# Layer 0 attention: the scaling of the probabilities goes from GpSimd to DVE

**Profiler page.** One profiled execution on the slowest core, in us unless ns is written; L12 is line 12 of the kernel. 1 busy time (PEld: TensorE's weight loads), 2 busy tenths in 40 slices (PEclk: granted clock), 3 DMA queues, 4 the chain that ended last, 5 costly groups with the idle time before them and its releaser, 6 DMA issues. The chain is left out here.

```text
span 1723.7 us, 30194 instructions
## 1 busy us (share of the span) xinstructions
PE 1475.5 (86%) x9952; PEld 721.9 (42%) x9955; DVE 1083.7 (63%) x2501; ACT 905.4 (53%) x1904; POOL 596.0 (35%) x527
## 2 busy tenths in 40 slices
PE   6886999999988729999374899999999998729998
PEld 3333444444437716666241233333333333617776
DVE  8814555555543546676495999999999990611111
ACT  3352777777750003333021599999999998202221
POOL 7532999999971433333420000000000000431111
PEclk9987999999998859999686699999999999859999
DMA  6335222224509112111523000000000000422441
GB/s 224 121 125 168 85 85 84 84 85 141 144 2 342 51 65 59 53 57 37 174 62 87 18 2 17 18 18 2 18 18 2 1 2 7 175 102 85 142 151 59
DMA packets 95976, 136.71 MB, mean 79 GB/s; under 512 B 15695, under 2 KB 73942, under 8 KB 95454
## 3 DMA queue, kind: packets, MB, share of 16 engines
q1 hardware_dynamic: 89438, 121.11, 22.3%
q0 software_dynamic: 6400, 13.83, 2.3%
HBM read 78.96 MB, written 60.47 MB: 81 GB/s over the span
## 5 line engine op out<-in xcount | busy, mean ns | idle before, releaser
L2164 ACT ACTIVATE prob<-psum 128x512 f32<-128x512 f32 (+1 forms) x832 | 444.9, 595 | 83.8 <-PE psum L2254 71.3
L2202 DVE TENSOR_REDUCE mx<-psum 128x2 f32<-128x802 f32 x512 | 470.4, 985 | 23.1 <-PE psum L2238 22.0
L849 POOL TENSOR_SCALAR attention_room<-attention_room 128x416 f32<-128x416 f32 x256 | 333.5, 1323 | 61.7 <-DVE attention_room L883 61.7
L2268 PE MATMUL psum<-prob,big 128*32 128x256 f32 (+1 forms) x3328 | 266.4, 393 | 4.6 <-ACT accs L2158 4.6
L890 DVE CUSTOM_DVE_ANT_0 mask_area<-psum,mask_area 128x416 f32<-128x416 f32 x256 | 140.3, 586 | 123.2 <-PE psum L930 123.2
L2238 PE MATMUL psum<-k,q 48*128 48x401 f16 x1024 | 184.3, 355 | 31.6 <-DVE mx L2202 15.6
L2348 POOL IOTA x_and_y<- 128x16 f32 x1 | 0.2, 161 | 559.4 <-POOLq L2127 559.4
L859 ACT ACTIVATE attention_room<-mask_area,attention_room 128x416 f32<-128x416 f32 x256 | 162.1, 637 | 21.2 <-DVE attention_room L890 21.2
L2254 PE MATMUL psum<-q,k 49*128 49x512 f16 (+1 forms) x832 | 167.4, 387 | 0.0
L868 ACT COPY mask_area<-psum 128x512 f32<-128x512 f32 (+1 forms) x128 | 95.4, 745 | 91.6 <-PE psum L946 80.1
L915 PE MATMUL psum<-mask_area,attention_room 128*64 128x512 f32 (+1 forms) x512 | 139.0, 623 | 1.0 <-DVE big L877 1.0
(11 more groups left out here) (268 smaller groups left out, 2062.0 us busy)
## 6 DMA issues: line engine op xcount, KB each, us to landing
xbuf_d<-zeros SPq DMA_DIRECT2D x8, 2064.0 KB, 10.4
big<-in_w SPq DMA_DIRECT2D x16, 1024.0 KB, 9.3
w<-in_w SPq DMA_DIRECT2D x2, 4096.0 KB, 23.6
xbuf_d<-zeros SPq DMA_DIRECT2D x1, 6168.0 KB, 29.5
rows<-xbuf_d SPq DMA_DIRECT2D x8, 771.0 KB, 4.7
rows<-xbuf_d SPq DMA_DIRECT2D x40, 129.0 KB, 2.1
qh_d<-high SPq DMA_DIRECT2D x8, 512.0 KB, 2.7
ql_d<-low SPq DMA_DIRECT2D x8, 512.0 KB, 3.6
```

The source lines that it names most:

```text
L849: nc.gpsimd.tensor_scalar(prob[u % TLAG][:, h, :], prob[u % TLAG][:, h, :], recip[:, u % TLAG, h:h + 1], None, ALU.mult).then_inc(scaled, 1)
L2164: nc.scalar.activation(prob[0:r, i % NP, :], psum[0:r, SCORE + i % SCORE_PLACES, :], ACT.Exp, scale=DK1 ** -0.5).then_inc(exp_done, 1)
L2202: V.tensor_reduce(out, psum[:, place(n):place(n) + G0, 0:MAX_BLOCK], AX.X, ALU.max).then_inc(max_free, 1)
L2268: mm = T.matmul(psum[s * VW:(s + 1) * VW, ACC, cols], vS[0:r, t, h * VW:(h + 1) * VW], prob[0:r, (n * SUB + s) % NP, cols], start=(t == 0 ...
```

**Old kernel.**

- median of 3 runs: 1724.25 us
- profiled execution: 1725.46 us, span 1723.7 us
- granted TensorE clock, whole span: 0.925
- PE busy: 1475.5 us (86%)
- DVE busy: 1083.7 us (63%)
- ACT busy: 905.4 us (53%)
- GpSimd (POOL) busy: 596.0 us (35%)

**Reference program.**

```python
q = (layernorm(x) @ W_Q)   # 16 heads of 64, 2048 queries
k, v = ctx @ W_K, ctx @ W_V  # 1601 keys, of which a mask leaves some
scores = einsum('bhsd,bhtd->bhst', q, k) / 8
scores = where(mask, -1e9, scores)
attn = softmax(scores, axis=-1)
out = einsum('bhst,bhtd->bhsd', attn, v)   # then @ W_O
```

**Change tried.** GpSimd's loop is removed. DVE, right behind the reciprocal of a position, waits for it and multiplies the probabilities of both heads by it. DVE's wait for an earlier scaling goes, since both are now in its own list. Buffers, lags and all other waits are as they were.

```diff
     def gpsimd(pool):
-        for u in range(POSITIONS):
-            pool.wait_ge(recip_ready, u + 1)
-            for h in range(G0):
-                nc.gpsimd.tensor_scalar(prob[u % TLAG][:, h, :], prob[u % TLAG][:, h, :], recip[:, u % TLAG, h:h + 1], None, ALU.mult).then_inc(scaled, 1)
+        pass
...
                 dve.wait_ge(exp_done, (u + 1) * G0)
-                if u >= TLAG:
-                    dve.wait_ge(scaled, (u - TLAG + 1) * G0)
                 V.reciprocal(recip[:, u % TLAG, :], total[:, u % TLAG, :]).then_inc(recip_ready, 1)
+                dve.wait_ge(recip_ready, u + 1)
+                for h in range(G0):
+                    V.tensor_scalar(prob[u % TLAG][:, h, :], prob[u % TLAG][:, h, :], recip[:, u % TLAG, h:h + 1], None, ALU.mult).then_inc(scaled, 1)
```

**After the run.** Run time went down by 1.3%.

The changed kernel takes 1702.28 us (median of 4 runs, 1701.5 to 1703.09), against 1724.32 us for the kernel before (4 runs). The ratio is 0.9873, with a 95% interval from 0.9862 to 0.9885: 22 us less. The profiled execution took 1702.03 us, its span 1700.3 us, at a mean granted clock of 0.929.

A forecast was written before the change was run, and what follows sets the result against it. GpSimd was taken to bound the stage at 2.69 us a position, then PE and DVE together at likeliest 2.57; 0.12 x 128 = 15 us off 1724.32 us, the rest untouched, gave 1709 us, range 1698 to 1721.

The forecast's parts named there:

- GpSimd set the pace before: In the changed stage, GpSimd's two multiplications take 2.65 us a position, so a position costs about 2.69 us.
- PE and DVE together would set the new pace, at 2.50 to 2.60 us, likeliest 2.57: In the changed stage, PE and DVE would both limit a position once GpSimd's 2.65 us was gone.
- DVE would need 2.55 us a position: DVE's present 1.52 us a position, plus 0.98 us for two multiplications and about 0.05 us of waiting.
- A gain of 0.12 x 128 = 15 us: Saving per position times the stage's 128 positions, with the rest of the kernel untouched.
- a product of pace and count: The stage before the change, priced as about 2.69 us a position over 128 positions: 344 us.
- The way to a slower kernel: Multiplications of 0.65 us make DVE need 2.87 us a position; stage grows 23 us, to about 1747; slower: chance 0.10.

**Why the prediction was right, and what was mis-sized.**

The forecast was 1709 us, with a range of 1698 to 1721; measured were 1702.28 us, against 1724.32 before. The main cause: GpSimd's two multiplications held every position to 2.69 us, and with them on DVE, PE's own work sets the pace, at 2.556 us.

*GpSimd set the pace before.* Right, and the main cause. Its two multiplications took 2 x 1.324 us of the 2.69 us of a position, and it was busy for 48.27 of 50 us. With one of the two given to DVE, and the other left on GpSimd with its hand-over, the kernel took 1702.29 us, the same as with both on DVE. So the gain comes from halving or removing GpSimd's sum, not from dropping the hand-over to a third engine.

*PE and DVE together would set the new pace, at 2.50 to 2.60 us, likeliest 2.57.* The size was nearly right (2.55), the "together" was not: PE sets it alone. With DVE's multiplications left out altogether the kernel took 1700.87 us, at an unchanged pace; with one third of the score products left out, a cut on PE alone, it fell to 1682.74 us.

*DVE would need 2.55 us a position.* Too much. With one multiplication more, DVE was the limit at 2.63 us, and that multiplication moved the next start by 0.35 us, which leaves about 2.28 us for the changed kernel. I priced a multiplication at 0.49 us, between the shown lengths for 256 and 512 elements with two per-row operands; with one operand it shows 0.434 us (whether the second operand makes the difference was not tried), and the next starts 0.35 us after it, since neighbours overlap. Two multiplications at 0.35 in place of 0.49 us are 0.28 us, the whole of the error. It cost nothing, as DVE was not the limit; that the wrong 2.55 us fell on PE's own 2.556 was luck.

*A gain of 0.12 x 128 = 15 us.* This is the term that was mis-sized: 22 us were measured. A steady position gained 0.13 to 0.14 us (2.69 to 2.556), over the 127 steps from the first transposes to the last 17 us, 2 us more than forecast. The rest is the two ends of the stage, which a product of pace and count leaves out: it gave 344 us for a stage that took 356.0. From the first scoring to the first transposes 1.7 us were saved (6.3 to 4.6), and from the last transposes to the last block copy 1.6 us (8.2 to 6.6), since a multiplication on GpSimd takes 0.9 us longer, and the first and the last position have to pass through two of them. In between, the 127 steps took 322.2 us (341.5 before) where 127 x 2.556 gives 324.6: the first and last few steps are shorter, down to 1.7 us. At the start and the end PE has less to do in a step, and it seems to use that now, while GpSimd's work was the same at every position. That is 2.4 us more; 17 + 1.7 + 1.6 + 2.4 is 22.7, and the stage gained 22.6. The parts were read from the traces, not tested by runs of their own.

*The way to a slower kernel: a multiplication of 0.65 us, if lying in SBUF gains nothing.* It did not happen: 0.434 us. In this stage of the kernel before, DVE's copies out of PSUM take 552 ns for 384 elements and 691 for 512, 1.09 ns for each further element; its multiplications from SBUF in other stages take 406 ns for 256 and 537 for 512, 0.51 ns for each further element. The Trainium skill, "VectorE: DVE Perf Modes", section "Mode 2×_2P — use both read ports for one tensor", says that a single-source float32 operation from SBUF to SBUF delivers two results a cycle and one that reads PSUM does not. These rows agree: the multiplications take half the time for an element.

*What the prediction did not see.* It took the two engines to be independent. With GpSimd kept as busy as before, on tiles that nobody waits for, DVE's multiplications rose from 434 to 587 ns in the mean, DVE became the limit at 2.60 us a position, and the kernel took 1710.45 us, some 7 us more than the changed one. So about a third of the gain depends on GpSimd's silence when the whole multiplication goes to DVE. The Trainium skill, "SBUF — State Buffer", section "SBUF: two separate sides", says that a DVE instruction in a two-port mode and a GpSimd instruction exclude each other, the later one waiting for the whole of the other. That they hold each other up agrees; that it lasts for the whole does not. GpSimd was busy without a break at 1407 ns an instruction, the first of DVE's two multiplications of a position was not held up even when it started 0.43 us into an instruction of GpSimd's that took 1.32 us, and the longest of the second ones took 786 ns, 0.35 us over the usual 434.

**What to carry to other kernels.**

When an engine's busy time per step equals the step, move work until the next engine's sum is the step, and price the gain as the old sum less the next one's; here half of the work moved would have done as well as all of it. Then add the two ends of the stage, where the slow engine's latency stands in full and the next engine has less to do: they gave a quarter of this gain. A pace is best checked by counting an instruction in a fixed window, and who sets it by taking work off each candidate in turn.

**What the hardware showed that I had not expected.**

DVE and GpSimd hold each other up, but not in the way that I had thought. With one head each and DVE 0.06 us ahead, DVE's instruction took 437 ns as ever and GpSimd's 1566 instead of 1324. With GpSimd busy all the time, GpSimd's took 1407 ns in the mean, and of DVE's two multiplications, one right behind the other, the first took 435 to 444 ns in each of the 120 positions concerned, wherever in a GpSimd instruction it started, and the second 695 to 786. So the engine that starts second is not always the one that pays, nor is a first multiplication always spared: in the kernel with one head each, the last position's, which started 0.49 us into a GpSimd instruction, took 591 ns. What decides it, and why the delay ends at about 0.35 us, was not tried. Three such multiplications in a row with GpSimd silent took 428 to 438 ns each, so that the row alone is not the reason.

In the kernel before, DVE's masking beside an always busy GpSimd took 586 ns, and 585 in the changed kernel with GpSimd silent: an operation that reads PSUM and one SBUF tile was not disturbed.
